# One bank for B, two alternating banks for the other small products

**Profile.** One profiled execution on the slowest core, in us unless ns is written; L12 is line 12 of the kernel. 1 busy time (PEld: TensorE's weight loads), 2 busy tenths in 40 slices (PEclk: granted clock), 3 DMA queues, 4 the chain that ended last, 5 costly groups with the idle time before them and its releaser, 6 DMA issues.

```text
span 5129.6 us, 55546 instructions
## 1 busy us (share of the span) xinstructions
PE 4197.8 (82%) x13184; PEld 2434.0 (47%) x13184; DVE 4480.0 (87%) x5290; ACT 3556.8 (69%) x6434; POOL 4458.4 (87%) x3768
## 2 busy tenths in 40 slices
PE   3358888888888888888888888888888888888899
PEld 1134544454544454554445544444454444554455
DVE  4989999889988889999989989899999889999961
ACT  4567676777776777776777776777776777776653
POOL 4999898988988998898998989999898998898960
PEclk6579999999999999999999999999999999999999
DMA  4767676767676666676666677666676766676750
GB/s 124 161 140 152 148 151 150 152 135 148 150 153 148 150 139 147 147 153 149 151 138 144 151 151 152 148 141 147 148 152 151 151 138 146 149 155 147 155 120 9
DMA packets 253459, 735.86 MB, mean 143 GB/s; under 512 B 30240, under 2 KB 30512, under 8 KB 252528
## 3 DMA queue, kind: packets, MB, share of 16 engines
q0 software_dynamic: 147456, 536.94, 53.1%
q1 hardware_dynamic: 105584, 194.39, 13.2%
HBM read 176.52 MB, written 17.83 MB: 38 GB/s over the span
## 4 chain that ended last, share of the span: by engine, by line
POOL 60%; issue 17%; DMA 9%; PE 6%; DVE 4%; ACT 3%; POOLq 1%; SPq 0%; DVEq 0%; ACTq 0%
POOL hbuf L845 38%; DMA yacc<-hbuf 9%; POOL yacc L856 6%; POOL half_bn L855 3%; PE f_ps L268 3%; POOL zs L888 3%; POOL dt L892 3%; DVE hbuf L723 2%; POOL yacc L867 2%; POOL ln_scale L830 1%; PE f_ps L302 1%; POOL t_acc L882 1%; POOL o_n L879 1%; DVE dtu L699 1%; PE r_ps L321 1%
## 5 line engine op out<-in xcount | busy, mean ns | idle before, releaser
L845 POOL TENSOR_TENSOR hbuf<-hbuf,c_s 128x1024 f32<-128x1024 f32 x1024 | 2699.6, 2636 | 45.8 <-DVE hbuf L723 27.3
L723 DVE TENSOR_TENSOR_SCAN hbuf<-da,dbu_ps 128x512 f32<-128x512 f32 x2048 | 2381.6, 1204 | 226.7 <-DMA yacc<-hbuf 201.6
L481 ACT ACTIVATE da<-dt,vec 128x508 f32<-128x508 f32 x2048 | 1347.2, 708 | 39.1 <-DVE hbuf L723 22.5
L713 DVE TENSOR_TENSOR dbu_ps<-dtu,b_ps 128x512 f32<-128x512 f32 x2048 | 1319.3, 684 | 39.3 <-issue 31.1
L268 PE MATMUL f_ps<-t_t,w_s 128*128 128x512 f32 x2048 | 1092.7, 668 | 300.4 <-DVE t_acc L681 242.0
L521 ACT ACTIVATE h<-f_ps,bn 128x512 f32<-128x512 f32 x1024 | 783.8, 769 | 660.0 <-PE f_ps L268 657.8
L302 PE MATMUL f_ps<-wo_s,h 128*128 128x256 f32 x4096 | 1060.9, 388 | 0.9 <-ACT h L521 0.9
L856 POOL DMA_DIRECT2D yacc<-hbuf x1024 | 914.8, 893 | 109.8 <-issue 109.3
L268 PE MATMUL f_ps<-h,w_s 128*128 128x512 f32 x2048 | 941.0, 597 | 22.8 <-DVE t_acc L681 21.8
L302 PEld LDWEIGHTS f_ps<-wo_s,h 128*128 128x128 f32 x4096 | 762.4, 197 | 216.9 <-issue 131.6
L268 PEld LDWEIGHTS f_ps<-t_t,w_s 128*128 128x128 f32 x2048 | 410.2, 207 | 808.0 <-issue 398.6
(11 more groups left out here) (88 smaller groups left out, 3821.0 us busy)
## 6 DMA issues: line engine op xcount, KB each, us to landing
yacc<-hbuf POOLq DMA_DIRECT2D x1024, 512.0 KB, 5.7
c_s<-c_hbm SPq DMA_DIRECT2D x512, 256.0 KB, 3.5
x_in<-in_x SPq DMA_DIRECT2D x32, 512.0 KB, 5.5
t_acc<-in_x SPq DMA_DIRECT2D x32, 512.0 KB, 7.5
out_y<-t_acc SPq DMA_DIRECT2D x32, 512.0 KB, 5.8
w_s<-in_w SPq DMA_DIRECT2D x2, 2048.0 KB, 9.8
wo_s<-in_wo SPq DMA_DIRECT2D x1, 2048.0 KB, 16.4
w_in_s<-in_w_in SPq DMA_DIRECT2D x1, 1024.0 KB
```

The lines of the kernel that those rows point to most:

```text
L481: ins = act.activation(by_time(da[s % 2][:, d, :], 1), by_time(dt[par][:, d, :], 1), ACT.Exp, scale=a_neg[:, d, s:s + 1])
L713: dve.tensor_tensor(dbu_ps[:, c % 2, :], dtu[par][:, c, :], b_ps[s % 2][:, :], ALU.mult).then_inc(dbu_done, 1)
L723: dve.tensor_tensor_scan(hbuf[s % 2][:, c, :], da[s % 2][:, c, :], dbu_ps[:, c % 2, :], 0.0, ALU.mult, ALU.add).then_inc(scan_done, 1)
L845: pool.tensor_tensor(h, h, c, ALU.mult).then_inc(hp_done, 1)
```

**Starting point.**

| what | value |
|---|---|
| time, median of 3 | 5143.54 us (5142.16 to 5144.66) |
| profiled execution, its time | 5131.42 us |
| profiled execution, its span | 5129.6 us |
| TensorE busy | 4197.8 us (82%) |
| VectorE busy | 4480.0 us (87%) |
| ScalarE busy | 3556.8 us (69%) |
| GpSimd busy | 4458.4 us (87%) |
| chain that ended last | GpSimd 60%, issue 17%, DMA 9%, TensorE 6%, VectorE 4%, ScalarE 3% |

**Reference program.**

```python
# _ln_c(x) goes in; per sequence:
xz = xr @ W_in.T                       # 256 -> 1024
xp, z = jnp.split(xz, 2, axis=-1)
xc = depthwise_causal_conv(xp, W_conv) # 4 taps along time
u = jax.nn.silu(xc + b_conv)
x_dbl = u @ W_xproj.T                  # dt_raw (16), B (16), C (16)
dt = jax.nn.softplus(dt_raw @ W_dt.T + b_dt)
def step(h, inps):                     # h: 512 channels x 16 states
    h = h * jnp.exp(dt_t[..., None] * A) + dt_t[..., None] * B_t[:, None, :] * u_t[..., None]
    y = jnp.einsum('bds,bs->bd', h, C_t)
y = (ys + u * D_param) * silu(z)
out = layernorm(y @ W_out.T) * gamma + beta
t = x + out
# experts on x = _ln_t(t), weights from a softmax over the batch mean
w = softmax(mean(x, 0) @ Wr + br)
h = relu(bn(x @ W1 + b1)); h = relu(bn(h @ W2 + b2)); y = h @ Wo + bo
t = t + sum_e w[:, e] * y[:, e]
```

**Patch.** One bank of `b_ps` goes to `r_ps`. The broadcast of B for a state waits until all four products of the state before it are done, where it waited for those of the state before that one. Every use of `r_ps` takes the bank that the use before it did not take, and `wait_bank` waits for the reader of the use before the last. The order of work on each engine is as it was, and no instruction but waits is added or removed. The diff, cut to its core:

```diff
         dbu_ps = ps("dbu_ps", [P, 2, G])
-        b_ps = [ps(f"b_ps{i}", [P, G]) for i in range(2)]
+        b_ps = ps("b_ps", [P, G])
         f_ps = [ps(f"f_ps{i}", [P, G]) for i in range(3)]
-        r_ps = ps("r_ps", [P, G])
+        r_ps = [ps(f"r_ps{i}", [P, G]) for i in range(2)]
...
+        TURN_X, PROJ_X, OUT, ROWS, DELTA, TURN_T, ROUTE, Z, R_USES = 0, 2, 6, 8, 9, 13, 15, 16, 20
...
             def broadcast_b(k, par, s):
                 if s == 0:
                     pe.wait_ge(rows_ready, k + 1)
-                if not (first(k, 1) and s < 2):
-                    pe.wait_ge(dbu_done, DC * (DS * k + s - 1))
-                pe.matmul(b_ps[s % 2][:, :], sel_r[:, s:s + 1].to_broadcast([P, P]), rows_r[par][:, :],
+                if not (first(k, 1) and s == 0):
+                    pe.wait_ge(dbu_done, DC * (DS * k + s))
+                pe.matmul(b_ps[:, :], sel_r[:, s:s + 1].to_broadcast([P, P]), rows_r[par][:, :],
                           start=True, stop=True).then_inc(b_ready, 1)
...
+                def used(n, at):
+                    if not isinstance(n, int):
+                        return True
+                    if at in range(TURN_X, OUT) or at in range(ROWS, TURN_T):
+                        return -1 <= n <= NG - 2
+                    if at >= Z:
+                        return 0 <= n <= NG - 1
+                    return 1 <= n <= NG
+
+                def wait_bank(at):
+                    n, at = k, at - 2
+                    while not (at >= 0 and used(n, at)):
+                        if at < 0:
+                            n, at = n - 1, at + R_USES
+                            if isinstance(n, int) and n < -1:
+                                return
+                        else:
+                            at -= 2
+                    if at < PROJ_X:
+                        pe.wait_ge(xt_ready, KC * (n + 1) + at - TURN_X + 1)
+                    elif at < OUT:
+                        pe.wait_ge(conv_done, DC * (n + 1) + at - PROJ_X + 1)
+                    elif at < ROWS:
+                        pe.wait_ge(o_copied, 4 * (n - 1) + 2 * (at - OUT) + 2)
+                    elif at < DELTA:
+                        pe.wait_ge(rows_ready, n + 2)
+                    elif at < TURN_T:
+                        pe.wait_ge(relu_done, DC * (n + 1) + at - DELTA + 1)
+                    elif at < ROUTE:
+                        pe.wait_ge(tt_ready, KC * (n - 1) + at - TURN_T + 1)
+                    elif at < Z:
+                        pe.wait_ge(lg_step, LG_STEPS * (n - 1) + 1)
+                    else:
+                        pe.wait_ge(zs_ready, DC * n + at - Z + 1)
+
                 def turn_x(c):
                     if c == 0:
                         pe.wait_ge(ln_out[LN_C], p + 1)
-                        if not first(k, 1):
-                            pe.wait_ge(zs_ready, DC * k)
-                        elif not first(k, 0):
-                            pe.wait_ge(relu_done, DC * p)
-                    else:
-                        pe.wait_ge(xt_ready, KC * p + 1)
-                    turn(r_ps, x_in, c).then_inc(xt_ps, 1)
+                    wait_bank(TURN_X + c)
+                    turn(r_ps[c], x_in, c).then_inc(xt_ps, 1)
 
                 def project_x(d):
                     if d == 0:
                         pe.wait_ge(xt_ready, KC * (p + 1))
-                    else:
-                        pe.wait_ge(conv_done, DC * p + d)
-                    in_projection(r_ps[:, :], d * P, x_t[1 - par]).then_inc(xp_ps, 1)
+                    wait_bank(PROJ_X + d)
+                    in_projection(r_ps[d % 2][:, :], d * P, x_t[1 - par]).then_inc(xp_ps, 1)
...
                 def project_out(half):
-                    if half == 1:
-                        pe.wait_ge(o_copied, 4 * f + 2)
-                    else:
+                    if half == 0:
                         pe.wait_ge(gated, 2 * (f + 1))
-                        if project:
-                            pe.wait_ge(conv_done, DC * (p + 1))
-                        else:
-                            pe.wait_ge(zs_ready, DC * k)
-                    out_projection(half)
+                    wait_bank(OUT + half)
+                    out_projection(half, r_ps[half])
...
                     if d == 0:
                         pe.wait_ge(rows_ready, p + 1)
-                    else:
-                        pe.wait_ge(relu_done, DC * p + d)
-                    pe.matmul(r_ps[:, :], w_dt_r[:, d * P:(d + 1) * P], rows_r[1 - par][:, :],
+                    wait_bank(DELTA + d)
+                    pe.matmul(r_ps[1 - d % 2][:, :], w_dt_r[:, d * P:(d + 1) * P], rows_r[1 - par][:, :],
                               start=True, stop=True).then_inc(dt_ps, 1)
...
                 def project_z(d):
-                    if d > 0:
-                        pe.wait_ge(zs_ready, DC * k + d)
-                    elif mix:
-                        pe.wait_ge(lg_step, LG_STEPS * f + 1)
-                    else:
-                        pe.wait_ge(relu_done, DC * (p + 1))
-                    in_projection(r_ps[:, :], DI + d * P, x_t[par]).then_inc(z_ps, 1)
+                    wait_bank(Z + d)
+                    in_projection(r_ps[d % 2][:, :], DI + d * P, x_t[par]).then_inc(z_ps, 1)
...
-                    dve.tensor_tensor(dbu_ps[:, c % 2, :], dtu[par][:, c, :], b_ps[s % 2][:, :],
+                    dve.tensor_tensor(dbu_ps[:, c % 2, :], dtu[par][:, c, :], b_ps[:, :],
```

More of the change, by code:

```diff
@@ L304, in layer3, with out_projection @@
                 mm.then_inc(l3_ps, 1)
-            def out_projection(half):
+            def out_projection(half, bank):
                 for j in range(2):
@@ L309, in out_projection @@
                     for c in range(DC):
-                        mm = pe.matmul(r_ps[:, j * DM:(j + 1) * DM], yacc_f[:, c, tile * P:(tile + 1) * P],
+                        mm = pe.matmul(bank[:, j * DM:(j + 1) * DM], yacc_f[:, c, tile * P:(tile + 1) * P],
                                        w_out_s[:, c, :], start=(c == 0), stop=(c == DC - 1))
@@ L365, in project_x @@
                         pe.wait_ge(xt_ready, KC * (p + 1))
-                    else:
-                        pe.wait_ge(conv_done, DC * p + d)
-                    in_projection(r_ps[:, :], d * P, x_t[1 - par]).then_inc(xp_ps, 1)
+                    wait_bank(PROJ_X + d)
+                    in_projection(r_ps[d % 2][:, :], d * P, x_t[1 - par]).then_inc(xp_ps, 1)
                 def project_out(half):
-                    if half == 1:
-                        pe.wait_ge(o_copied, 4 * f + 2)
-                    else:
+                    if half == 0:
                         pe.wait_ge(gated, 2 * (f + 1))
-                        if project:
-                            pe.wait_ge(conv_done, DC * (p + 1))
-                        else:
-                            pe.wait_ge(zs_ready, DC * k)
-                    out_projection(half)
+                    wait_bank(OUT + half)
+                    out_projection(half, r_ps[half])
                 def project_rows():
                     pe.wait_ge(u_ready, DC * (p + 1))
-                    if mix:
-                        pe.wait_ge(o_copied, 4 * f + 4)
+                    wait_bank(ROWS)
                     for c in range(DC):
-                        mm = pe.matmul(r_ps[:, :], w_x_s[:, c, :], dtu[1 - par][:, c, :],
+                        mm = pe.matmul(r_ps[0][:, :], w_x_s[:, c, :], dtu[1 - par][:, c, :],
                                        start=(c == 0), stop=(c == DC - 1))
@@ L392, in project_dt @@
                         pe.wait_ge(rows_ready, p + 1)
-                    else:
-                        pe.wait_ge(relu_done, DC * p + d)
-                    pe.matmul(r_ps[:, :], w_dt_r[:, d * P:(d + 1) * P], rows_r[1 - par][:, :],
+                    wait_bank(DELTA + d)
+                    pe.matmul(r_ps[1 - d % 2][:, :], w_dt_r[:, d * P:(d + 1) * P], rows_r[1 - par][:, :],
                               start=True, stop=True).then_inc(dt_ps, 1)
                 def turn_t(c):
-                    if c == 1:
-                        pe.wait_ge(tt_ready, KC * f + 1)
-                    else:
+                    if c == 0:
                         pe.wait_ge(ln_out[LN_T], f + 1)
-                        if project:
-                            pe.wait_ge(relu_done, DC * (p + 1))
-                        else:
-                            pe.wait_ge(o_copied, 4 * f + 4)
-                    turn(r_ps, o_n, c).then_inc(tt_ps, 1)
+                    wait_bank(TURN_T + c)
+                    turn(r_ps[1 - c], o_n, c).then_inc(tt_ps, 1)
                 def route():
                     pe.wait_ge(tt_ready, KC * (f + 1))
+                    wait_bank(ROUTE)
                     for n in range(GN):
@@ L414, in route @@
                             lo = (b * GN + n) * P
-                            mm = pe.matmul(r_ps[:, n * NE:(n + 1) * NE], t_t[1 - par][:, c, lo:lo + P],
```

(25 more changed lines are left out.)

**Effect.** The edit hardly moved the run time (+0.3%).

| what | before | after |
|---|---|---|
| time, median of 9 runs | 5143.54 us (5137.79 to 5149.0) | 5159.81 us (5151.39 to 5163.49) |
| ratio | | 1.003, 95% interval 1.0019 to 1.004 |
| span of the profiled execution | 5129.6 us | 5152.7 us |

The account below looks back on a forecast made before the run. It took the loop as paced in turn by GpSimd, VectorE and TensorE, with TensorE around the output projection deciding; 5143.5 + 63 - 10 = 5196 us, predicted 5193 us, range 5130 to 5235, slower 0.70.

Parts of the forecast that it names:

- GpSimd waits at the variance step: GpSimd, idle 3.92 us for its variance in nearly every group, 156.2 us in all; what delays its releaser delays the group.
- The broadcast holds layer 1 by 2.0 us: State 4: broadcast of B waits for the fourth product, so layer 1 starts 2.0 us later; about 63 us over 31 groups.
- the work behind layer 1 as back to back: TensorE and ScalarE from layer 1 through output projection, relu, copies and silus run without gaps until GpSimd gets its variance.
- The second bank gives back 10 us: Second work bank removes waits for delta, z and convolution, mostly hidden in the loop; 10 us back, mostly in bodies without scan.
- The strongest way to the other side: Freed projections bring expert results to VectorE earlier, group starts 3 us sooner, about 5110 us; faster by over 0.2%: 0.17.

**Why the prediction was right on the direction and wrong on the size.**

Averages below are over groups 4 to 28 of the profiled executions, and places in a group are counted from GpSimd's first product of the group.

The main cause of the slower time is one wait. With a single bank for B, the broadcast of B for state 5 must wait for all four products of state 4, and TensorE, which works in a fixed order, holds layer 1 and the output projection behind it. With that half of the change alone the kernel took 5195.0 us, 55 us more than before; with that half and only this one broadcast moved behind the first half of layer 1 it took 5135.1 us, as before (ratio 0.9992). The second bank for the other products pays most of it back, which leaves 5159.8 us, 0.3% slower. In the changed kernel the same move of one broadcast brought 5159.8 down to 5116.2 us. A second, smaller cost is that VectorE's long operations now hold up GpSimd more often, 1.16 us per group.

- **GpSimd waits at the variance step, so a delay there counts.** The prediction read this from GpSimd's idle 3.92 us in one group and 156.2 us in all. Right: with the B half alone this wait grew from 156.2 to 206.5 us.
- **The broadcast holds layer 1 by 2.0 us, 63 us in all.** Right within a few us for the half alone: the variance step came 1.94 us later and the kernel took 55 us more. That 2.0 and 1.94 agree so closely is in part luck. Layer 1 started 2.40 us later (37.30 instead of 34.89 us), since it began 0.46 us behind the fourth product and not 0.25 us, and the product itself came 0.15 us later. From there to the end of the first half of the output projection TensorE then needed 6.25 instead of 6.70 us, which the prediction had as unchanged. It took the work behind layer 1 as back to back, and in the group it read it was: layer 1 took 3.20 us there, partly at the lower clock, as in 13 of 25 groups. In the 12 others, at full clock, the output projection waited 0.51 us in the single bank for the last convolution tap. With one B bank layer 1 was slow in 15 of 25 groups.
- **The second bank gives back 10 us, since its waits lie where GpSimd is dense.** This is the step that failed, a term of the sum that was sized too small: the second bank gives back 38.2 us (spans of 5190.9 and 5152.7 us without and with it; 35 us by the medians). By stretches of the two traces: 14.19 us before the first scan (GpSimd's first product at 92.59 and 78.40 us), 6.32 us in groups 0 to 3, 15.35 us in groups 4 to 28, 2.35 us behind them. With 55 and 38 us in place of 63 and 10 us the sum gives 5160.5 us, against 5159.8 us measured. The prediction had placed its 10 us mostly in the bodies without a scan, with no number for them. The first of these alone gave 14.19 us, since at the start the serial convolution and delta projections are the path and no GpSimd work hides their waits (GpSimd's first long wait fell from 47.8 to 33.6 us); and it gave the loop next to nothing, where 15.35 us came from.
- **Inside the loop the second bank did two things, and the sum had a term for neither.** Up to the variance step it gives 1.56 us per group: VectorE ends the fourth product of state 4 0.58 us earlier in the group, and from there to the end of the first half of the output projection TensorE needs 0.98 us less, most of it time in which it ran at the lower clock without the bank (layer 1 took up to 3.4 us there and 1.72 us in every group with it, from its start to that of the output projection). Behind the variance step it takes 0.95 us per group back (99.67 to 100.62), as VectorE's two long operations, the compensation (delta's correction) and the discretisation (delta times u), now meet GpSimd at a worse moment. With these two operations cut to four columns, that stretch was the same before and after the change (97.84 and 97.73 us). The gain in the loop hangs on the wait for B: with the broadcast for state 5 moved behind the first half of layer 1, the second bank lost 5.0 us in these 25 groups instead of giving 15.35 us. So that its waits in the loop are hidden was right where that broadcast is out of the way.
- **The strongest way to the other side, the z and delta projections starting the group 3 us sooner.** Half right: VectorE's discretisation did start 3.3 us earlier against GpSimd (13.94 us ahead of the group's first product instead of 10.60). But VectorE then waited for GpSimd's stores, 377.3 us instead of 201.6 us in all, and the group became no shorter (155.54 us instead of 154.00; 154.27 us with the broadcast moved).

What follows for the change as a whole: the 2.0 us were the cost of an order, not of a missing bank. With the second work bank kept and that one broadcast moved, the kernel took 5116.2 us, ratio 0.9957 to the kernel before; its loop is no shorter (154.27 against 154.00 us per group), and the gain lies ahead of it and behind it. Why TensorE's clock fell in some groups and not in others was not taken apart, nor why VectorE's head start does not reach further and which of the alternating uses brings it.

The meeting of the two engines, read in the timeline of the changed kernel, VectorE's compensation and GpSimd beside it. The small operation is the addition of one column into `half_bn` that GpSimd does ahead of each store:

```profile
2611.90 2.69 POOL L860 TENSOR_TENSOR hbuf<-hbuf,c_s 128x1024 f32<-128x1024 f32 x1
2614.09 2.65 DVE L749 SCALAR_TENSOR_TENSOR yacc<-zs,yacc 128x2048 f32<-128x2048 f32 x1
...
2614.66 2.13 POOL L870 TENSOR_TENSOR half_bn<-consts 128x1 f32<-128x1 f32 x1
2616.74 0.89 POOL L871 DMA_DIRECT2D yacc<-hbuf  x1
```

And in a group of the kernel before:

```profile
2456.68 2.69 POOL L845 TENSOR_TENSOR hbuf<-hbuf,c_s 128x1024 f32<-128x1024 f32 x1
...
2459.59 0.89 POOL L856 DMA_DIRECT2D yacc<-hbuf  x1
2460.20 2.68 POOL L845 TENSOR_TENSOR hbuf<-hbuf,c_s 128x1024 f32<-128x1024 f32 x1
2463.03 2.05 POOL L855 TENSOR_TENSOR half_bn<-consts 128x1 f32<-128x1 f32 x1 [0.16 <-POOL hbuf L845]
...
2459.74 5.29 DVE L734 SCALAR_TENSOR_TENSOR yacc<-zs,yacc 128x2048 f32<-128x2048 f32 x1
```

The small operation takes 0.19 us when alone. After the change it arrives while the compensation runs and is held until it ends, in 30 of 32 groups; so is the one beside the discretisation, in 29. Before, these were 19 and 28. Averaged over groups 4 to 28, the small operations cost 10.08 us per group instead of 8.86 us. Before, the meetings at the compensation were mixed. In some groups a product got in first and VectorE was held too (the 5.29 us above); in some no small operation was held, and a product was stretched to about 4 us instead. Over the whole trace, small operations took over 1 us 47 times before and 59 times after, and products over 3 us 14 times before and 3 times after. VectorE's two long operations, which waited in their turn, take 5.05 instead of 6.84 us per group. So VectorE's busy time falls by 50 us, while that of GpSimd, which sets the pace there, rises by 22 us.

**What to carry to other kernels.**

When a buffer is taken away, look at what stands behind the longer wait in the order of the engine that issues it: of sixteen later broadcasts per group one carried nearly the whole cost, the one ahead of work that the next engine already waited for, and moving that one instruction behind its neighbour gave the 55 us back. Cost the start of the kernel apart from its loop, since waits that the loop hides are on the path there. Look at more than one group before calling work back to back: the clock of a burst, and with it the wait that ends last, can differ from group to group. A second buffer that lets one engine run ahead also moves its long operations against those of the engine that paces the loop, so look in the trace at what the two will meet.

**What the runs showed of the hardware.**

- An operation of VectorE with two SBUF inputs and one of GpSimd that reads SBUF took turns as wholes. GpSimd's small operation, 0.19 us alone, took 2.13 us when it began 0.57 us into a compensation of 2.65 us, and VectorE's compensation, at least 2.26 us long, took 5.29 us when by the trace a product of 2.68 us began 0.46 us after it. With the two VectorE operations cut, the longest small operation of all 1024 was 0.22 us. The Trainium skill, "SBUF — State Buffer", section "SBUF: two separate sides", calls the pair of ports that the two engines share an exclusive lock that whoever starts first holds for the whole instruction; these rows agree with it, save that in the second case the operation with the later start in the trace went first. GpSimd's issue of a store was running when the compensation began (2459.59 to 2460.48); whether that held it up is not shown.
- Behind the same idle time TensorE's matmuls ran at either of two clocks. With one B bank alone, behind 2.50 us of idle, four matmuls took 3.43 us at a granted clock of 0.67 in one group, and behind 2.49 us they took 1.88 us in another; in the changed kernel they took 1.88 us at 1.00 behind 0.63 us. The Trainium skill, "TensorE: Matmul & The Clock Gate", section "What's actually happening", tells of two levels, 1.2 and 2.4 GHz, set by how busy the array has been; the two levels are those of these rows. The slower burst came at this place in 13 of 25 groups before the change (1.96 us idle) and in 15 with one B bank alone (2.5 us). It came in none of the 25 after the change, although TensorE idled 2.5 us there in 7 of them, and 3.7 us on average ahead of the broadcast before that one. So the idle time right ahead of a burst does not decide by itself; what does was not taken apart.
